# A graph kernel whose weights for the next chunk are made between the sums of the present one

## The chip, the cores and the metric

One core of a Trainium2 chip runs one program: TensorE (matrix products), VectorE, ScalarE, GpSimd and SyncE work at the same time, each through its own instructions in order, and meet at semaphores. The metric is the device time of one launch in microseconds.

## The reference

The input is a graph of 12500 nodes with 256 features and 212500 sorted edges, self loops among them. The kernel computes two layers; the change is in the first, a graph attention:

```python
h  = layernorm(x) @ W_layer.T + b_layer
a1 = h @ w_a1.T + b_a1;  a2 = h @ w_a2.T + b_a2          # one score of each node as target, as source
v  = leaky_relu(a1[row] + a2[col], 0.01)                 # per edge
m  = segment_max(v, row);  ev = exp(v - m[row])
att = ev / segment_sum(ev, row)[row]
x1 = x + segment_sum(att[:, None] * h[col], row)
```

The second layer is a mixture of four experts over `layernorm(x1)`. Its weights come from a second, smaller attention over 131072 of the edges and the self loops, which here is called the gate stage.

## The kernel before

The first graph works in steps of 128 edges, all of one block of 128 target nodes. There are 1856 steps in 64 chunks of 29 (`C = 29`). Two rings of 29 slots hold the gathered rows `h` of the edges' sources, 257 numbers each: 256 features and the source's score. GpSimd gathers them, one indirect DMA per step (L627), up to two chunks ahead: gather q waits until the sum of step q - 58 is done (L626).

One step is a product on TensorE (L1663): a 128 x 128 matrix `hot`, which sends each edge to its target with its weight, times the 128 gathered rows. ScalarE makes `hot` in two operations, `distance` (L718, two steps ahead) and the weighting (L739). VectorE adds the product into the block's sums (L1244), after multiplying these by `falls`, which corrects for a new maximum. Three PSUM banks hold products (`BANKS`), four buffers hold `hot` matrices. Each chunk, VectorE loads the numbers of 15 and then of 14 blocks into registers (L1231).

The weights of a chunk need a running maximum over its edges, within steps and from step to step and chunk to chunk. That is a chain which crosses engines: TensorE turns small tables (`turn_marks` L1635, then L1643 to L1656), VectorE scans them (`marks` L1181, `weights_of` L1189), ScalarE does the exponential and copies (L727 to L734, L743). In the kernel before, this chain stands between chunks: when the last sum of chunk c is added, VectorE does the marks and weights of chunk c + 1, and only then comes its first product. TensorE turns the marks of the next chunk after product 4, and ScalarE prepares row numbers (`rows_of`) in iteration 20.

VectorE also sorts the keys of the second graph beside the sums: before the adds named in `SORT_AT` it does one unit of that work (L1238), five a chunk; TensorE's part of the sort comes two sums later (L1668). No planner is at work: the order is that of the code, engine by engine.

Of the kernel before, what the change touches and what calls it, by code (L numbers as in the profile page):

```python
# [214 lines left out]
def program(nc, a, out, consts):  # L215
    ctx = ExitStack()
    with ctx:
# [440 lines left out]
        def _(act):  # L658
# [59 lines left out]
                act.activation(hot[:, q % HOTS, :], iota_row[:, :], ACT.Abs,  # L718
                               bias=neg_rows[:, c % 2, j:j + 1]).then_inc(apart, 1)

            act.wait_ge(marks_made, 1)
            rows_of(0)
            for q in range(AHEAD):
                distance(q)
            for c in range(CHUNKS):
                p = c % 2
                act.wait_ge(scores_turned, c + 1)  # L727
                act.activation(rings[p][:, :, D], ones_col.broadcast_to([P, C]), ACT.Identity).then_inc(ones_set, 1)
                act.wait_ge(exp_ready, c + 1)
                act.activation(EX, VM[:, 0, :], ACT.Exp).then_inc(exp_done, 1)  # L730
                act.wait_ge(weights_turned, c + 1)
                act.copy(weights[:, p, 0, :], ps_weights[:, 0:C]).then_inc(weights_kept, 1)
                act.activation(weights[:, p, 1, :], ps_weights[:, 0:C], ACT.Identity,
                               scale=-1.0).then_inc(weights_kept, 1)  # L734
                act.wait_ge(weights_kept, 2 * c + 2)
                for j in range(C):
                    q = c * C + j
                    act.wait_ge(apart, q + 1)
                    act.activation(hot[:, q % HOTS, :], hot[:, q % HOTS, :], ACT.Relu,  # L739
                                   scale=weights[:, p, 1, j:j + 1], bias=weights[:, p, 0, j:j + 1]).then_inc(hot_ready, 1)  # L740
                    if j == 0:
                        act.wait_ge(falls_turned, c + 1)
                        act.activation(falls[:, p, :], ps_weights[:, C:2 * C], ACT.Identity, bias=1.0).then_inc(falls_kept, 1)  # L743
                    if j == 20 and c < CHUNKS - 1:
                        rows_of(c + 1)
# [78 lines left out]
        def _(dve):  # L824
            done, ask = Tally(dve_done), Tally(to_turn)

            def link(ins, tally=None):

                tally = tally or done
                dve.wait_ge(tally.sem, tally.add(ins))  # L830
# [350 lines left out]
            def marks(c):  # L1181

                dve.wait_ge(marks_turned, c + 1)
                done.add(dve.tensor_scalar(brought[:, 2:3], ps_marks[:, 0:1], -1.0, None, ALU.add))
                link(dve.tensor_scalar(EB[:, 1:P + 1], ps_marks, 0.5, BIG, ALU.subtract, ALU.mult), taken)
                dve.tensor_tensor_scan(FSB[:, 1:P + 1], EB[:, 1:P + 1], EB[:, 1:P + 1], BIG, ALU.min,
                                       ALU.min).then_inc(firsts_ready, 1)

            def weights_of(c):  # L1189
# [5 lines left out]
                dve.wait_ge(resets_turned, c + 1)  # L1195
                dve.tensor_copy(resets[:, :], ps_resets).then_inc(resets_kept, 1)
                dve.wait_ge(scores_turned, c + 1)
                dve.wait_ge(firsts_ready, c + 1)
                done.add(dve.scalar_tensor_tensor(T1[:, edges], EB[:, edges], -1.0, ps_scores, ALU.mult, ALU.min))
                link(dve.tensor_tensor(v2[:, edges], ps_scores, EB[:, edges], ALU.min))  # L1200
                done.add(dve.tensor_tensor_scan(AD[:, edges], EB[:, edges], T1[:, edges], -BIG, ALU.min, ALU.max))
                link(dve.tensor_tensor_scan(MF[:, edges], EB[:, edges], v2[:, edges], -BIG, ALU.min, ALU.max), lasts)
                done.add(dve.tensor_copy(chain[:, p, 0:1], chain[:, 1 - p, C:C + 1]))
                done.add(dve.memset(AD[:, 0:1], -BIG))
                done.add(dve.tensor_tensor_scan(mm[:, ::-1], EB[:, 1:P + 2][:, ::-1], MF[:, 0:P + 1][:, ::-1], -BIG,
                                                ALU.min, ALU.max))
                dve.wait_ge(resets_kept, c + 1)
                dve.wait_ge(dve_done, done.n)
                dve.wait_ge(lasts_turned, c + 1)
                dve.tensor_tensor_scan(chain[:, p, 1:C + 1], resets[:, :], ps_lasts, chain[:, p, 0:1],  # L1210
                                       ALU.min, ALU.max).then_inc(chain_ready, 1)
                dve.wait_ge(chain_turned, c + 1)
                done.add(dve.tensor_copy(v2[:, 0:1], ps_chain[:, 1:2]))
                link(dve.tensor_copy(brought[:, 0:2], ps_chain))
                done.add(dve.scalar_tensor_tensor(AD[:, 0:P + 1], FSB[:, 0:P + 1], ca, AD[:, 0:P + 1], ALU.min, ALU.max))
                link(dve.scalar_tensor_tensor(mm, FSB[:, 0:P + 1], cm, mm, ALU.min, ALU.max))
                link(dve.tensor_tensor(VM, VM, AD[:, 0:P + 1].rearrange("p (o n) -> p o n", o=1).broadcast_to([C, 2, P + 1]), ALU.add))
                link(dve.scalar_tensor_tensor(VM, VM, 0.01, VM, ALU.mult, ALU.max))
                dve.tensor_tensor(v2, v2, mm, ALU.subtract).then_inc(exp_ready, 1)
                dve.wait_ge(exp_done, c + 1)  # L1220
                link(dve.tensor_scalar(fall, EX[:, 0:1], 1.0, None, ALU.subtract))
                dve.tensor_scalar(MF[:, edges], iota_row[0:C, :], brought[:, 2:3], fall, ALU.is_equal,
                                  ALU.mult).then_inc(falls_ready, 1)

            def add_chunk(c):

# [3 lines left out]
                for first, n in ((0, 15), (15, C - 15)):  # L1230
# [315 lines left out]
        def _(pe):  # L1546
# [81 lines left out]
                if unit in gate_turns:  # L1628
                    sort_turn(*gate_turns[unit])

            def turn_marks(c):

                if c:
                    pe.wait_ge(marks_taken, c)
                pe.transpose(ps_marks, RV[:, c * C:(c + 1) * C], ident_bf[:, :]).then_inc(marks_turned, 1)  # L1635

            pe.wait_ge(lin_copied, TILES)
            pe.wait_ge(marks_made, 1)
            turn_marks(0)
            for c in range(CHUNKS):  # L1640
                p = c % 2
                pe.wait_ge(firsts_ready, c + 1)
                pe.transpose(ps_resets, FSB[:, P:P + 1].broadcast_to([C, 2]), ident[0:C, 0:C]).then_inc(resets_turned, 1)  # L1643
                pe.wait_ge(resets_kept, c + 1)
                pe.wait_ge(rows_landed[p], 16 * C * (c // 2 + 1))
                pe.transpose(ps_scores, rings[p][:, :, D], ident[:, :]).then_inc(scores_turned, 1)
                pe.wait_ge(lasts_ready, c + 1)
                pe.transpose(ps_lasts, FT[:, 390:650].rearrange("p (v n) -> p n v", v=2)[:, P, :],
                             ident[0:C, 0:C]).then_inc(lasts_turned, 1)
                pe.wait_ge(chain_ready, c + 1)  # L1650
                pe.transpose(ps_chain, chain[:, p, 0:C], ident[0:2, 0:2]).then_inc(chain_turned, 1)
                pe.wait_ge(exp_done, c + 1)
                pe.transpose(ps_weights[:, 0:C], EX[:, 1:P + 1], ident[0:C, 0:C]).then_inc(weights_turned, 1)
                pe.wait_ge(weights_kept, 2 * c + 2)
                pe.wait_ge(falls_ready, c + 1)
                pe.transpose(ps_weights[:, C:2 * C], MF[:, 1:P + 1], ident[0:C, 0:C]).then_inc(falls_turned, 1)  # L1656
# [190 lines left out]
```

## Time and profile before

Three runs took 5057.89, 5061.30 and 5060.92 us, a median of 5060.92 us. The profiled execution has a span of 6911.7 us; of the runs' times none is its own, and it was so much slower that its stretches can't be read as those of a timed run.

| profiled execution | us |
|---|---|
| span from first to last instruction | 6911.7 |
| up to the first product of the first graph | 675.7 |
| the 64 chunks, to the end of the last add | 2952.9 |
| from there to the first hidden layer of the experts | 167.2 |
| experts and gate stage, to the end | 3115.9 |

A line of the timeline has the start, the length, engine, line of the kernel and operation, output and inputs, how many instructions were merged, and in brackets how long the engine sat idle before it and what released it. "issue" means that it waited for nothing that the profile shows, "remote" that the releaser is not known.

### The profile page before, as it was taken

How to read it: one execution, taken by the hardware profiler on the slowest of the kernel's cores; microseconds unless marked ns; L12 is line 12 of the kernel's file. 1: busy time of each engine (PE TensorE's matmuls, PEld its weight loads, DVE VectorE, ACT ScalarE, POOL GpSimd, SP SyncE). 2: the span in 40 equal slices, each digit the busy share in tenths (PEclk: the TensorE clock that was granted, in tenths of full speed). 3: DMA queues.
4: the chain of work that ended last, by engine and by line, in shares of the span. 5: the costliest groups of instructions: out<-in, count | busy, mean ns of one | idle time of the engine just before them, and what ended most of it. 6: DMA issues, size and time to landing. Idle time of an engine off the chain costs nothing.

```text
span 6911.7 us, 57628 instructions
## 1 busy us (share of the span) xinstructions
PE 3753.1 (54%) x13909; PEld 2554.0 (37%) x13909; DVE 3168.5 (46%) x7238; ACT 2519.0 (36%) x6769; POOL 2930.0 (42%) x3037
## 2 busy tenths in 40 slices
PE   1433555555555555555557225555555545548987
PEld 1222222233323233223236114344444434436765
DVE  8887455555555555444446001223333222224557
ACT  1211444444444455444454002233233322224521
POOL 0002656566556576656531763333333444440001
PEclk9766677767666677666675557777777777778988
DMA  3113333333333333333336111111111111111138
GB/s 110 57 37 76 83 81 84 81 83 83 80 81 83 81 89 89 87 80 87 84 84 230 13 13 29 24 27 27 27 39 29 24 24 26 23 24 35 39 117 304
DMA packets 270277, 478.83 MB, mean 69 GB/s; under 512 B 78347, under 2 KB 174038, under 8 KB 264332
## 3 DMA queue, kind: packets, MB, share of 16 engines
q0 software_dynamic: 128928, 271.00, 16.5%
q1 hardware_dynamic: 141036, 204.30, 8.7%
q8 instruction: 118, 1.93, 0.1%
q14 instruction: 195, 1.60, 0.1%
HBM read 363.43 MB, written 111.63 MB: 69 GB/s over the span
## 4 chain that ended last, share of the span: by engine, by line
PE 37%; DVE 22%; issue 16%; another core or an unknown queue 15%; ACT 5%; DVEq 4%; POOL 0%; DMA 0%; SPq 0%; ACTq 0%; POOLq 0%
PE ps L1663 14%; PE ps L1717 8%; PE ps L1730 8%; DVE MEM L1244 4%; DVEq L1231 3%; ACT hot L739 2%; DVE MEM L908 2%; DVE MEM L910 2%; ACT hot L718 2%; DVE MEM L1421 2%; PE ps L1693 1%; DVE MEM L921 1%; DVE MEM L922 1%; PE ps L1781 1%
## 5 line engine op out<-in xcount | busy, mean ns | idle before, releaser
L627 POOL DMA_INDIRECT MEM<-h_table,MEM x1856 | 1805.7, 973 | 1733.9 <-DVE MEM L1024 605.5
L1663 PE MATMUL ps<-MEM,hot 128*128 128x257 f32 x3712 | 1497.0, 528 | 732.6 <-ACT hot L739 380.4
L640 POOL DMA_INDIRECT MEM<-gate_table,FI x1122 | 1083.1, 965 | 1589.8 <-DVE MEM L1403 1037.8
L1244 DVE SCALAR_TENSOR_TENSOR MEM<-MEM,FI,ps 128x257 f32 x1856 | 895.3, 482 | 1312.6 <-PE ps L1663 583.5
L1663 PEld LDWEIGHTS ps<-MEM,hot 128*128 128x128 f32 x3712 | 799.8, 248 | 1368.5 <-ACT hot L739 748.1
L718 ACT ACTIVATE hot<-iota_row,FI 128x128 f32<-128x128 f32 x1856 | 735.1, 396 | 887.6 <-PE ps L1663 422.3
L1730 PE MATMUL ps<-MEM 128*128 128x256 f32 x3136 | 811.8, 409 | 216.1 <-issue 199.1
L1717 PE MATMUL ps<-MEM 128*128 128x256 f32 x3136 | 810.8, 410 | 212.3 <-issue 189.8
L739 ACT ACTIVATE hot<-hot,FI 128x128 f32<-128x128 f32 x1856 | 889.0, 479 | 2.2
L1421 DVE TENSOR_TENSOR MEM<-MEM,ps 60x128 f32 x1122 | 314.2, 280 | 1064.8 <-remote 535.6
L1717 PEld LDWEIGHTS ps<-MEM 128*128 128x128 f32 x3136 | 631.0, 205 | 335.4 <-issue 219.8
L1730 PEld LDWEIGHTS ps<-MEM 128*128 128x128 f32 x3136 | 628.0, 205 | 338.7 <-issue 230.0
L1781 PE MATMUL ps<-MEM 128*60 128x128 bf16 x1122 | 119.3, 239 | 863.0 <-DVE MEM L1421 692.9
L779 ACT ACTIVATE MEM<-ps,b_cols 128x256 f32<-128x256 f32 x784 | 313.6, 470 | 741.6 <-PE ps L1717 394.5
L808 ACT ACTIVATE MEM<-MEM 128x768 bf16<-128x768 f32 x187 | 157.6, 843 | 1095.6 <-remote 871.7
L1320 DVE TENSOR_TENSOR MEM<-ps,MEM 128x512 f32<-128x512 f32 x176 | 121.5, 690 | 885.8 <-remote 557.5
L1781 PEld LDWEIGHTS ps<-MEM 128*60 128x60 bf16 x1122 | 76.2, 115 | 949.8 <-issue 799.5
L803 ACT ACTIVATE MEM<-iota_row,FK 128x128 f32<-128x128 f32 x1122 | 348.1, 397 | 9.1 <-ACT MEM L808 0.4
L648 POOL DMA_DIRECT2D out<-MEM x48 | 34.9, 727 | 632.0 <-DVE MEM L1495 617.1
L1605 PE MATMUL ps<-ident,MEM 128*128 128x128 f32 x400 | 78.7, 374 | 213.3 <-DVE MEM L931 128.4
L1605 PEld LDWEIGHTS ps<-ident,MEM 128*128 128x128 f32 x400 | 69.9, 199 | 223.7 <-DVE MEM L931 129.8
L1643 PE MATMUL ps<-ident,FI 29*2 29x29 f32 x64 | 12.5, 195 | 254.6 <-issue 161.9
(288 smaller groups left out, 3260.9 us busy)
## 6 DMA issues: line engine op xcount, KB each, us to landing
y_rows<-MEM SPq DMA_DIRECT2D x176, 256.0 KB
MEM<-y_rows SPq DMA_DIRECT2D x44, 1024.0 KB, 6.0
MEM<-h_table,MEM POOLq DMA_INDIRECT x1856
h_table<-MEM SPq DMA_DIRECT2D x196, 128.5 KB, 2.7
MEM<-gate_table,FI POOLq DMA_INDIRECT x1122
x_rows<-MEM SPq DMA_DIRECT2D x14, 896.0 KB, 6.7
xT_tiles<-MEM SPq DMA_DIRECT2D x14, 896.0 KB, 4.3
MEM<-xT_tiles SPq DMA_DIRECT2D x98, 128.0 KB
```

Of the source, the lines that this page charges most:

```text
L627: pool.indirect_dma_start(rings[c % 2][:, j, :], None, h_table, bass.IndirectOffsetOnAxis(ap=GI.bitcast(I32)[:, q:q + 1], axis=0)).then_in ...
L640: pool.indirect_dma_start(GR[:, c % GATE_RING, j, :], None, gate_table, bass.IndirectOffsetOnAxis(ap=FI.bitcast(I32)[:, q:q + 1], axis=0)) ...
L718: act.activation(hot[:, q % HOTS, :], iota_row[:, :], ACT.Abs, bias=neg_rows[:, c % 2, j:j + 1]).then_inc(apart, 1)
L739: act.activation(hot[:, q % HOTS, :], hot[:, q % HOTS, :], ACT.Relu, scale=weights[:, p, 1, j:j + 1], bias=weights[:, p, 0, j:j + 1]).then ...
L779: act.activation(hidT[:, n % 2, f, :], ps[:, (n % 2) * 1024 + f * 256:(n % 2) * 1024 + (f + 1) * 256], ACT.Gelu, bias=b1_cols[:, 4 * (n % ...
L803: act.activation(off_rows[:, j, :], iota_row[:, :], ACT.Abs, scale=-1.0, bias=rel[:, at + j:at + j + 1]).then_inc(off_made, 1)
L1244: dve.scalar_tensor_tensor(target, target, falls[:, p, j:j + 1], ps[:, at:at + ROW], ALU.mult, ALU.add).then_inc(added, 1)
L1421: dve.tensor_tensor(target, target, ps[0:3 * CH, bank:bank + P], ALU.add).then_inc(agg_added, 1)
L1663: pe.matmul(ps[:, at:at + ROW], hot[:, q % HOTS, :], rings[p][:, j, :], start=True, stop=True).then_inc(summed, 1)
L1717: ins = pe.matmul(ps[:, (n % 2) * 1024 + f * 256:(n % 2) * 1024 + (f + 1) * 256], w1[:, k, e * HID + f * P:e * HID + (f + 1) * P], xe[:, g ...
L1730: ins = pe.matmul(ps[:, at + t * 256:at + (t + 1) * 256], hidT[:, n % 2, f, t * P:(t + 1) * P], w2[:, 4 * (n % 4) + f, :], start=f == 0, s ...
L1781: ins = pe.matmul(ps[0:3 * CH, at:at + P], parts[:, b * BATCH + j].rearrange("p k c -> p (k c)"), plain[:, b % 2, j, :], start=True, stop= ...
```

## The change

The chain of a chunk is cut into seven steps for TensorE, six for VectorE and five for ScalarE. Those of chunk 0 run ahead of the loop, those of chunk c + 1 behind fixed sums of chunk c: behind products 2, 8, 13, 17, 19, 23 and 25 on TensorE, behind adds 5, 9, 14, 18, 20 and 24 on VectorE, and in iterations 3, 14, 21, 23 and 26 on ScalarE, there after the weighting and the next `distance`. The operations are the same. The sorting points move. TensorE's first step waits for `falls_kept` of the chunk before in place of `marks_taken`.

The constants:

```diff
-SORT_AT = (3, 8, 13, 18, 23)
+SORT_AT = (1, 7, 11, 16, 26)
+PE_WEIGHTS_AT = (2, 8, 13, 17, 19, 23, 25)
+DVE_WEIGHTS_AT = (5, 9, 14, 18, 20, 24)
+ACT_WEIGHTS_AT = (3, 14, 21, 23, 26)
```

ScalarE:

```diff
+            def weight_step(c, k):
+                if k == 0:
+                    rows_of(c)
+                if k == 1:
+                    act.wait_ge(scores_turned, c + 1)
+                    act.activation(rings[p][:, :, D], ones_col.broadcast_to([P, C]), ACT.Identity).then_inc(ones_set, 1)
+                if k == 2:
+                    act.wait_ge(exp_ready, c + 1)
+                    act.activation(EX, VM[:, 0, :], ACT.Exp).then_inc(exp_done, 1)
+                if k == 3:
+                    act.wait_ge(weights_turned, c + 1)
...
+                if k == 4:
+                    act.wait_ge(falls_turned, c + 1)
+                    act.activation(falls[:, p, :], ps_weights[:, C:2 * C], ACT.Identity, bias=1.0).then_inc(falls_kept, 1)
...
                     if q + AHEAD < GNN.steps:
                         distance(q + AHEAD)
+                    if j in ACT_WEIGHTS_AT and c < CHUNKS - 1:
+                        weight_step(c + 1, ACT_WEIGHTS_AT.index(j))
```

VectorE, whose step 0 is the old `marks`, step 1 the copy of the resets, step 2 the scans within steps (it waits for the scores), step 3 the scan over steps (it waits for `lasts_turned`), step 4 the maxima and the leaky ReLU (it waits for `chain_turned`) and step 5 the falls (it waits for `exp_done`):

```diff
-            marks(0)
+            for k in range(len(DVE_WEIGHTS_AT)):
+                weight_step(0, k)
             for c in range(CHUNKS):
-                weights_of(c)
                 add_chunk(c)
-                if c < CHUNKS - 1:
-                    marks(c + 1)
...
                         dve.scalar_tensor_tensor(target, target, falls[:, p, j:j + 1], ps[:, at:at + ROW],
                                                  ALU.mult, ALU.add).then_inc(added, 1)
+                        if j in DVE_WEIGHTS_AT and c < CHUNKS - 1:
+                            weight_step(c + 1, DVE_WEIGHTS_AT.index(j))
```

TensorE, whose steps turn the marks (0), the resets (1), the scores (2), the last maxima of the steps (3), the chain's result (4), the weights (5) and the falls (6):

```diff
+                if k == 2:
+                    pe.wait_ge(resets_kept, c + 1)
+                    pe.wait_ge(rows_landed[p], 16 * C * (c // 2 + 1))
+                    pe.transpose(ps_scores, rings[p][:, :, D], ident[:, :]).then_inc(scores_turned, 1)
...
                     pe.matmul(ps[:, at:at + ROW], hot[:, q % HOTS, :], rings[p][:, j, :],
                               start=True, stop=True).then_inc(summed, 1)
-                    if j == 4 and c < CHUNKS - 1:
-                        pe.wait_ge(falls_kept, c + 1)
-                        turn_marks(c + 1)
+                    if j in PE_WEIGHTS_AT and c < CHUNKS - 1:
+                        weight_step(c + 1, PE_WEIGHTS_AT.index(j))
                     if j - 2 in SORT_AT:
                         turn_at(c, SORT_AT.index(j - 2))
```

## Rows read from the trace of the kernel before

**Rows 1.** the head of the page.

```profile
span 6911.7 us, 57628 instructions
```

**Rows 2.** stretches: length, busy us of each engine (instructions), granted clock, DMA share, GB/s.

```profile
675.70:3628.60 2952.90, 1628.11 (x4313) 875.59 (x4313) 1485.78 (x3677) 1435.42 (x4088) 1770.71 (x1822) 0.70 0.32 84
3628.60:3795.80 167.20, 116.46 (x588) 110.08 (x588) 109.66 (x346) 83.05 (x183) 17.77 (x5) 0.56 0.70 237
...
6347.30:6512.50 165.20, 155.24 (x786) 127.31 (x784) 91.36 (x242) 95.57 (x241) 0.00 (x0) 0.98 0.12 39
6512.50:6911.70 399.20, 326.93 (x1456) 262.61 (x1454) 252.46 (x597) 96.72 (x229) 36.03 (x50) 0.87 0.52 188
```

**Rows 3.** TensorE's timeline beside gathers and without (start, length, idle before).

```profile
4290.21 0.58 PE L1730 MATMUL ps<-MEM 128*128 128x256 f32 x1 [1.52 <-issue]
...
6421.50 3.72 PE L1730 MATMUL ps<-MEM 128*128 128x256 f32 x16
```

**Rows 4.** VectorE's timeline of chunk 40, with sorting units.

```profile
2560.93 0.48 DVE L1244 SCALAR_TENSOR_TENSOR MEM<-MEM,FI,ps 128x257 f32 x1 [0.21 <-DVE MEM L1244]
...
2587.03 0.48 DVE L1244 SCALAR_TENSOR_TENSOR MEM<-MEM,FI,ps 128x257 f32 x1 [2.95 <-issue]
...
2597.95 0.48 DVE L1244 SCALAR_TENSOR_TENSOR MEM<-MEM,FI,ps 128x257 f32 x1 [0.21 <-DVE MEM L1244]
```

**Rows 5.** VectorE's timeline of chunk 62, without units, and the chain behind it.

```profile
3562.88 0.48 DVE L1244 SCALAR_TENSOR_TENSOR MEM<-MEM,FI,ps 128x257 f32 x1 [0.93 <-remote]
...
3595.71 0.48 DVE L1244 SCALAR_TENSOR_TENSOR MEM<-MEM,FI,ps 128x257 f32 x1 [0.21 <-DVE MEM L1244]
3596.11 0.14 DVE L1184 TENSOR_SCALAR brought<-ps 29x1 f32<-29x1 bf16 x1
...
3596.48 0.41 DVE L1186 TENSOR_TENSOR_SCAN FI<-FI 29x128 f32<-29x128 f32 x1
...
3597.76 0.28 DVE L1199 SCALAR_TENSOR_TENSOR FI<-FI,ps 29x128 f32<-29x128 f32 x1 [0.41 <-PE ps L1646]
...
3599.11 0.41 DVE L1205 TENSOR_TENSOR_SCAN FI<-FI 29x129 f32<-29x129 f32 x1
...
3600.18 0.15 DVE L1213 COPY FI<-ps 29x1 f32<-29x1 f32 x1 [0.30 <-PE ps L1651]
...
3601.96 0.28 DVE L1219 TENSOR_TENSOR FI<-FI 29x129 f32<-29x129 f32 x1
...
3602.80 0.34 DVE L1222 TENSOR_SCALAR FI<-iota_row,brought 29x128 f32<-29x128 f32 x1
```

**Rows 6.** the page's group of the gathers.

```profile
L627 POOL DMA_INDIRECT MEM<-h_table,MEM x1856 | 1805.7, 973 | 1733.9 <-DVE MEM L1024 605.5
```

**Rows 7.** GpSimd's timeline in chunk 40 and at its end.

```profile
2588.90 1.96 POOL L627 DMA_INDIRECT MEM<-h_table,MEM  x1 [0.30 <-PE ps L1663]
...
2599.22 0.95 POOL L627 DMA_INDIRECT MEM<-h_table,MEM  x1 [0.30 <-issue]
...
2604.22 0.95 POOL L627 DMA_INDIRECT MEM<-h_table,MEM  x1 [0.31 <-issue]
```

**Rows 8.** TensorE's timeline between chunks 62 and 63.

```profile
3597.41 0.32 PE L1646 MATMUL ps<-ident,MEM 128*29 128x128 f32 x1 [0.27 <-DVE resets L1196]
...
3603.84 2.51 PE L1663 MATMUL ps<-MEM,hot 128*128 128x257 f32 x5 [0.22 <-ACT hot L739]
```

**Rows 9.** the line of the register loads: shortest, median, longest in ns.

```profile
L1231 DVEq TENSOR_LOAD <-block_row x128: 1319/2489/3412, 675.7 to 3617.6; - x128
```

**Rows 10.** ScalarE's timeline between chunks 62 and 63.

```profile
3602.28 0.31 ACT L730 ACTIVATE FI<-FI 29x129 f32<-29x129 f32 x1 [4.26 <-DVE FI L1219]
3602.98 0.18 ACT L732 COPY FI<-ps 128x29 f32<-128x29 f32 x1 [0.40 <-PE ps L1653]
...
3603.30 0.49 ACT L739 ACTIVATE hot<-hot,FI 128x128 f32<-128x128 f32 x1
```

**Rows 11.** a stretch with the first five sums of chunk 30.

```profile
2115.60:2120.06 4.46, 4.46 (x10) 3.08 (x10) 2.20 (x5) 4.26 (x13) 2.35 (x3) 0.50 0.14 36
```

More of the change, by code:

```diff
@@ L719, in distance @@
                                bias=neg_rows[:, c % 2, j:j + 1]).then_inc(apart, 1)
+            def weight_step(c, k):
+                p = c % 2
+                if k == 0:
[8 more added lines that the diff above has]
+                    act.wait_ge(weights_turned, c + 1)
+                    act.copy(weights[:, p, 0, :], ps_weights[:, 0:C]).then_inc(weights_kept, 1)
+                    act.activation(weights[:, p, 1, :], ps_weights[:, 0:C], ACT.Identity,
+                                   scale=-1.0).then_inc(weights_kept, 1)
+                if k == 4:
+                    act.wait_ge(falls_turned, c + 1)
+                    act.activation(falls[:, p, :], ps_weights[:, C:2 * C], ACT.Identity, bias=1.0).then_inc(falls_kept, 1)
             act.wait_ge(marks_made, 1)
-            rows_of(0)
+            for k in range(len(ACT_WEIGHTS_AT)):
+                weight_step(0, k)
             for q in range(AHEAD):
@@ L726, in _ @@
                 p = c % 2
[L727 to L734, printed above, removed]
                 act.wait_ge(weights_kept, 2 * c + 2)
@@ L1179, in _, with weight_step @@
             units = gate_units()
[L1181 to L1189, printed above, removed]
+            def weight_step(c, k):
                 p = c % 2
@@ L1202, in weights_of @@
[L1202 to L1221, printed above, removed]
@@ L1222, in weights_of @@
-                dve.tensor_scalar(MF[:, edges], iota_row[0:C, :], brought[:, 2:3], fall, ALU.is_equal,
-                                  ALU.mult).then_inc(falls_ready, 1)
+                if k == 0:
+                    dve.wait_ge(marks_turned, c + 1)
+                    done.add(dve.tensor_scalar(brought[:, 2:3], ps_marks[:, 0:1], -1.0, None, ALU.add))
+                    link(dve.tensor_scalar(EB[:, 1:P + 1], ps_marks, 0.5, BIG, ALU.subtract, ALU.mult), taken)
+                    dve.tensor_tensor_scan(FSB[:, 1:P + 1], EB[:, 1:P + 1], EB[:, 1:P + 1], BIG, ALU.min,
+                                           ALU.min).then_inc(firsts_ready, 1)
@@ new lines, in weight_step @@
+                if k == 1:
+                    dve.wait_ge(resets_turned, c + 1)
+                    dve.tensor_copy(resets[:, :], ps_resets).then_inc(resets_kept, 1)
+                if k == 2:
+                    dve.wait_ge(scores_turned, c + 1)
+                    dve.wait_ge(firsts_ready, c + 1)
+                    done.add(dve.scalar_tensor_tensor(T1[:, edges], EB[:, edges], -1.0, ps_scores, ALU.mult, ALU.min))
+                    link(dve.tensor_tensor(v2[:, edges], ps_scores, EB[:, edges], ALU.min))
+                    done.add(dve.tensor_tensor_scan(AD[:, edges], EB[:, edges], T1[:, edges], -BIG, ALU.min, ALU.max))
+                    link(dve.tensor_tensor_scan(MF[:, edges], EB[:, edges], v2[:, edges], -BIG, ALU.min, ALU.max), lasts)
+                    done.add(dve.tensor_copy(chain[:, p, 0:1], chain[:, 1 - p, C:C + 1]))
+                    done.add(dve.memset(AD[:, 0:1], -BIG))
+                    done.add(dve.tensor_tensor_scan(mm[:, ::-1], EB[:, 1:P + 2][:, ::-1], MF[:, 0:P + 1][:, ::-1], -BIG,
+                                                    ALU.min, ALU.max))
@@ new lines, in weight_step @@
+                if k == 3:
+                    dve.wait_ge(resets_kept, c + 1)
+                    dve.wait_ge(dve_done, done.n)
+                    dve.wait_ge(lasts_turned, c + 1)
+                    dve.tensor_tensor_scan(chain[:, p, 1:C + 1], resets[:, :], ps_lasts, chain[:, p, 0:1],
+                                           ALU.min, ALU.max).then_inc(chain_ready, 1)
+                if k == 4:
+                    dve.wait_ge(chain_turned, c + 1)
+                    done.add(dve.tensor_copy(v2[:, 0:1], ps_chain[:, 1:2]))
+                    link(dve.tensor_copy(brought[:, 0:2], ps_chain))
+                    done.add(dve.scalar_tensor_tensor(AD[:, 0:P + 1], FSB[:, 0:P + 1], ca, AD[:, 0:P + 1], ALU.min, ALU.max))
+                    link(dve.scalar_tensor_tensor(mm, FSB[:, 0:P + 1], cm, mm, ALU.min, ALU.max))
+                    link(dve.tensor_tensor(VM, VM, AD[:, 0:P + 1].rearrange("p (o n) -> p o n", o=1).broadcast_to([C, 2, P + 1]), ALU.add))
+                    link(dve.scalar_tensor_tensor(VM, VM, 0.01, VM, ALU.mult, ALU.max))
+                    dve.tensor_tensor(v2, v2, mm, ALU.subtract).then_inc(exp_ready, 1)
@@ L1637, in _ @@
             pe.wait_ge(lin_copied, TILES)
             pe.wait_ge(marks_made, 1)
-            turn_marks(0)
+            for k in range(len(PE_WEIGHTS_AT)):
+                weight_step(0, k)
             for c in range(CHUNKS):
                 p = c % 2
[L1642 to L1656, printed above, removed]
```

46 lines of the change are left out of this document (30 added, 16 removed).

## Prediction, made before the result was known

> **What bounds the kernel now.** I read the page first, then the stretches side by side, then single engines, and last the boundary between two chunks.
>
> The page gives a span of 6911.7 us, 1851 us more than the median of 5060.9 us [rows 1]. No sum may be made against the span before that difference has a place. While GpSimd issues gathers, TensorE is held: in the gate stage one matmul follows the last after 2.10 us (0.58 of work, and 1.52 idle that "issue" ended); with no gathers running, 16 such matmuls take 3.72 us [rows 3]. In the first graph every sum runs beside gathers. The timed runs cannot contain most of these stalls, so I rebuild them from undisturbed stretches. From 3628.60 to the first hidden layer at 3795.80 it is 167 us. Then 11.5 of 196 slots carry no gate work, 7.4 us each (two groups of 16 matmuls), 85 us. The stretch 6347.30 to 6512.50 holds two gate chunks in 165.2 us; sixteen of them make 1322 us. The rest takes 399 us [rows 2, 3]. That is 1973 us behind the first graph and 676 us ahead of it, so the first graph lasts about 5061 - 2649 = 2412 us in a timed run and ends at 3088, against 2953 us in the profile: 37.7 us a chunk. I give this an error of 70 us.
>
> Two paths can set a chunk.
>
> The **sums path** (VectorE's adds, then the chain of weights): from last add to last add it is 37.0 us in an undisturbed chunk with five sorting units (2560.93 to 2597.95) and 32.8 us in one without (3562.88 to 3595.71) [rows 4, 5]. The 224 units, counted in the code, end in chunk 44. So 45 x 37.0 + 19 x 32.8 = 2288 us, an end at 676 + 2288 = 2964.
>
> The **gather path**: 1856 gathers, 0.95 us each when undisturbed and 1805.7 us in all, with 0.30 us before each that nothing shortens [rows 6, 7]: 1806 + 557 = 2363 us from 629.0, if there is no break. A chunk of 29 takes 36.2 us, more where sorting lies beside it (1.96 us for the gather at 2588.90 [rows 7]). The last gather is issued at 629 + 2363 = 2992, and the last chunk follows: from its transpose of scores (3597.41) to the end of the loop (3628.60) 31.2 us [rows 2, 8]. The end is about 3023. Of the two, the gathers are the slower path, and nearer to the rebuilt 3088. GpSimd looks only 60% busy in the profile (1771 of 2953 us [rows 2]) because the stalled TensorE frees ring places late.
>
> **The change, part by part.**
>
> *Removed:* the chain between chunks. From the last add (ends 3596.19) to the first matmul (3603.84) it is 7.65 us [rows 5, 8]. VectorE works 5.6 us of it: 0.8 in step 0 (3 operations, 3596.11 to 3596.89), 0.2 in step 1, 1.8 in step 2 (7 operations, 3597.76 to 3599.52), 0.26 in step 3, 2.1 in step 4 (7 operations, 3600.18 to 3602.24), 0.5 in step 5 (2 operations, the second 3602.80 to 3603.14) [rows 5]. These same operations now stand between adds, so only what VectorE waited is won: 7.65 - 5.6 = 2.1 us. The wait for a chunk's first sum lies under the register load (1.3 to 3.4 us [rows 9]) in both kernels.
>
> *Put into waits:* an add starts 0.69 us after the last one, 0.48 of work and 0.21 of waiting [rows 4]; an inserted step fills that wait. Steps 1 and 3 fit in whole, the other four win about 0.25 each: 1.4 us. Upper gain: 3.5 us a chunk.
>
> *Added waits, steps 3 to 6.* The queues run in order, and the steps depend on each other across engines.
> - TensorE's step 4 (after matmul 19) waits for VectorE's scan after add 18, and matmul 20 stands behind it. A transpose takes about 0.3 us to the next engine [rows 5]; add 20 is then 0.3 us late.
> - ScalarE's step 2 (in iteration 21) waits for VectorE's step 4 after add 20, and the weighting of hot matrix 22 is queued behind it. From the end of step 4: 0.04, exp 0.31, weighting 0.49, 0.05 to the matmul [rows 5, 8, 10], one step of 0.69 and 0.1 to be seen, 1.7 us; add 21 hides 0.7, so 1.0 us.
> - ScalarE's step 3 (in iteration 23) waits for matmul 23 and the transpose behind it, about 0.05 + 0.56 + 0.34, then does two copies, 0.32 (3602.98 to 3603.30 [rows 10]), and only then weighting 24, which starts 1.3 to 1.7 us after weighting 23 instead of 0.69: 1.0 us.
> - Step 6 (after matmul 25) lies under the sorting unit at 26; without units it shows with 0.5 us.
>
> Together 2.3 us while a step takes 0.69. At the granted clock of 0.50 (1.2 GHz) five sums took 4.46 us, 0.89 each [rows 11]; over five or six steps that is 1 us more, 3.3. The level there is likely the lower one, since step 2 and the register load stand just before and leave TensorE idle. The trace of before shows no such interleaving; the bounds are 0 (all hidden) and 7.65 (all as today). I take 3.0, near the sum of the rows.
>
> *Sums path after:* 37.0 - 3.5 + 3.0 = 36.5 us with units, 32.8 - 3.5 + 3.5 = 32.8 without. That is won only where VectorE ends last, and it doesn't: what is late next is GpSimd, with 36.2 us and some 37 beside sorting.
>
> *Moved:* the scores of chunk c+1 are read after sum 13 of chunk c, so its 29 gathers must have landed some 16 steps sooner. In the first chunks there is no slack for that (the gathers begin only one chunk ahead), so TensorE waits there, with everything behind it; that costs nothing while GpSimd goes on. At the end it costs. From the last landing it was 31.2 us. Now chunk 62 still has 1.9 us for transpose and sum, 14 adds of 0.69 (9.7), steps 2 to 5 (3.6 net), the load at 15 (2.7: 2.95 us of idling in place of 0.21 at 2587.03 [rows 4]) and waits of 3.5: 21.4. Chunk 63 has a load of 3.4 with 0.25 around it, 28 x 0.69, a short load's 0.9 and 0.5 for the last add: 24.4. Sum 45.8, so +14 us. SP's and GpSimd's queues get no new wait, no DMA is added, and block rows still come a chunk ahead.
>
> *The sorting points* move from 3, 8, 13, 18, 23 to 1, 7, 11, 16, 26: the same units, their turns again two sums later. I take 0, with 0.2 us a chunk either way.
>
> A rule against the change, weighed: five gathers from 2599.22 to 2604.22 ran beside the weights of a chunk, whose last add began at 2597.95, at 0.94 to 0.95 us, like any other [rows 4, 7]. The Trainium skill (SBUF — State Buffer, the warning "DVE blocks DMA") says that GpSimd cannot write a DMA's descriptors while VectorE runs an operation in a two-port mode, such as a float32 copy within SBUF. By it the copy and the two scalar operations of steps 2 and 5, 0.6 us a chunk, would come on top of the gathers, 40 us in all; by the rows they cost nothing, and I follow the rows.
>
> **Sum.** +14 us in the first graph: 5061 + 14 = 5075 us. Against the profiled span the same sum would be 6926, if TensorE were held alike; since that hold hides part of the gathers' bound, the profile of after can come out otherwise.
>
> **The rivals.**
> - *The sums path sets the time* (faster): the rebuilt end of 3088 is 65 us past the gathers' 3023, which speaks for breaks between gathers; against it, the undisturbed chunks come out at 2964. From 45 x 0.5 = 22 us up to 45 x 3.5 = 157 would be won, but as long as GpSimd is no quicker outside the profile, its floor allows 65 - 14 = 51 us. I put it at 5020, 4970 to 5050.
> - *ScalarE's in-order waits cost more than they hide* (slower by far): exp and copies in iterations 21 and 23 stand in front of the weightings. If they come to 5 us instead of 3, a chunk with units takes 38.5, 1.5 more than the gathers: 45 x 1.5 = 67 us, 5128. It decides from about 3.5 us of waits.
> - *The weights lengthen the gathers*, as sorting does (1.96 us [rows 7]): 40 us, 5115 with the tail. Against it stand the five gathers at 0.95.
> - *The stalls are the kernel's own*, not the profile's: 7 us a chunk might go, over 300 us. The median forbids it, for the loop would have to last 2950 us.
>
> **How the numbers follow.** Forecast (gathers bind, 5060 to 5090) 0.48; sums path 0.34; ScalarE's waits 0.15; lengthened gathers 0.03. Under 0.2% (10 us) can't be told from no change. Half of the forecast's 0.48 lies above +10 us, nearly all the rest within 10: slower 0.24 + 0.16 = 0.40, same 0.22 + 0.05 = 0.27, faster 0.02 + 0.31 = 0.33. With the rivals the range is 4995 to 5120.
>
> **What would show it.** Right: GpSimd issues every 1.25 us and hardly ever waits for a sum, TensorE's step 2 waits for rows, the loop ends about 45 us after the last scores are read, and the adds from 18 to 26 stand 2 to 4 us further apart in all. Wrong: gathers that still wait for sums in most chunks (the sums path binds), gathers beside weights longer than 0.95 us, or chunks without units in under 36 us.

## The result: 34 us slower

Four runs of the kernel after took 5092.01 to 5095.02 us, median 5093.78; four of the kernel before took 5049.36 to 5061.30, median 5059.41. The ratio is 1.0068, with a 95% interval of 1.0055 to 1.0080: slower by 0.68%, where 0.28% was forecast.

The head of the page of after, against [rows 1]:

```profile
span 5090.7 us, 57565 instructions
```

The first profile of before was taken on a disturbed execution, so the kernel before was profiled once more (the first experiment below). Its head:

```profile
span 5060.0 us, 57628 instructions
```

This second profile is the one that after is compared with. Two stretches of each, as in [rows 2] (length; busy us and instructions of TensorE, its weight loads, VectorE, ScalarE, GpSimd; granted clock; DMA share; GB/s): from the first gather to the last add, and from the last transpose of scores to the last add. Before, second profile:

```profile
631.16:3052.23 2421.07, 1500.72 (x4333) 801.71 (x4331) 1520.59 (x3711) 1419.11 (x4098) 1818.27 (x1857) 0.79 0.40 104
3020.84:3052.23 31.39, 22.48 (x63) 11.84 (x63) 18.36 (x46) 22.22 (x62) 0.00 (x0) 0.77 0.35 112
```

After:

```profile
630.55:3084.72 2454.17, 1640.65 (x4333) 939.24 (x4331) 1476.28 (x3711) 1421.74 (x4098) 1817.47 (x1857) 0.71 0.39 103
3036.78:3084.72 47.94, 36.52 (x93) 20.40 (x93) 25.08 (x61) 32.72 (x90) 0.00 (x0) 0.69 0.37 116
```

The first graph got 33.1 us longer, 2454.2 against 2421.1; behind it both kernels take 2006 to 2008 us. Half of it is the tail, the second stretch: 47.9 against 31.4 us, +16.5. VectorE is busy 44 us less, and still everything ends later.

The other half is in the groups of the gathers, which answer to [rows 6] (busy us, mean ns | idle time before them and what ended it). Before, second profile:

```profile
L627 POOL DMA_INDIRECT MEM<-h_table,MEM x1856 | 1817.3, 979 | 1172.7 <-DVE MEM L1024 607.8 <-issue 377.3 <-PE ps L1663 187.6
```

After:

```profile
L630 POOL DMA_INDIRECT MEM<-h_table,MEM x1856 | 1816.5, 979 | 1193.1 <-DVE MEM L1037 607.2 <-issue 387.3 <-PE ps L1688 198.6
```

The wait ahead of the first gather (607.8, 607.2) isn't part of the loop. What remains is 564.9 us before, which is 1855 gaps of 0.305 us in the mean. Only one is clearly longer (1.3 us, in chunk 2, the same in both kernels): GpSimd never waited for a sum. After, it is 585.9: 21 us of waits for ring places, all in chunks 8 to 38, which have sorting units. The gathers themselves take the same time.

So the sum is: breaks between gathers +21, gathers' own time and start -1.4, last landing -3.6, tail +16.5: +32.5 us at the end of the loop (3084.7 against 3052.2). "Last landing" is the time from the end of the last gather to the reading of the last scores: 6.4 us in before (3014.43 to 3020.84), 2.8 us in after (3034.03 to 3036.78). The last gather of each, before (second profile) and then after:

```profile
3013.48 0.95 POOL L627 DMA_INDIRECT MEM<-h_table,MEM  x1 [0.30 <-issue]
3033.09 0.94 POOL L630 DMA_INDIRECT MEM<-h_table,MEM  x1 [0.30 <-issue]
```

Where the breaks come from is seen on VectorE. Its timeline in chunk 20 of after, adds 18 to 25 with the scan of step 3, and the first and last operation of step 4 (start, length, idle before):

```profile
1446.57 0.48 DVE L1260 SCALAR_TENSOR_TENSOR MEM<-MEM,FI,ps 128x257 f32 x1 [0.21 <-DVE MEM L1260]
1446.97 0.25 DVE L1224 TENSOR_TENSOR_SCAN chain<-resets,chain,ps 2x29 f32<-2x29 f32 x1
1447.26 0.48 DVE L1260 SCALAR_TENSOR_TENSOR MEM<-MEM,FI,ps 128x257 f32 x1
1448.78 0.48 DVE L1260 SCALAR_TENSOR_TENSOR MEM<-MEM,FI,ps 128x257 f32 x1 [1.03 <-PE ps L1688]
1449.18 0.14 DVE L1228 COPY FI<-ps 29x1 f32<-29x1 f32 x1
...
1450.96 0.28 DVE L1234 TENSOR_TENSOR FI<-FI 29x129 f32<-29x129 f32 x1
1451.17 0.47 DVE L1260 SCALAR_TENSOR_TENSOR MEM<-MEM,FI,ps 128x257 f32 x1
1453.39 0.48 DVE L1260 SCALAR_TENSOR_TENSOR MEM<-MEM,FI,ps 128x257 f32 x1 [1.75 <-PE ps L1688]
1454.24 0.48 DVE L1260 SCALAR_TENSOR_TENSOR MEM<-MEM,FI,ps 128x257 f32 x1 [0.38 <-PE ps L1688]
1456.45 0.48 DVE L1260 SCALAR_TENSOR_TENSOR MEM<-MEM,FI,ps 128x257 f32 x1 [1.73 <-PE ps L1688]
1457.31 0.48 DVE L1260 SCALAR_TENSOR_TENSOR MEM<-MEM,FI,ps 128x257 f32 x1
```

Three adds wait for a product, 1.03, 1.75 and 1.73 us in place of 0.21: the holes that the prediction placed at adds 20, 22 and 24. The sorting unit in front of add 26 (not shown) follows add 25. ScalarE's timeline beside it shows who is late, exp (L734) and the two copies (L737, L738) with the weightings (L755) queued behind them:

```profile
1451.27 0.31 ACT L734 ACTIVATE FI<-FI 29x129 f32<-29x129 f32 x1 [3.83 <-DVE FI L1234]
1451.49 0.48 ACT L755 ACTIVATE hot<-hot,FI 128x128 f32<-128x128 f32 x1
...
1454.37 0.18 ACT L737 COPY FI<-ps 128x29 f32<-128x29 f32 x1 [1.44 <-PE ps L1670]
1454.45 0.20 ACT L738 ACTIVATE FI<-ps 128x29 f32<-128x29 f32 x1
1454.54 0.49 ACT L755 ACTIVATE hot<-hot,FI 128x128 f32<-128x128 f32 x1
```

The waits of after in chunks 5 to 39 (us in total, times, longest) say the same of all 35 chunks. ScalarE stands 3.8 us in front of exp, 1.4 in front of the copies and 1.2 in front of the falls (L742):

```profile
ACT FI L734 <- DVE FI L1234: 132.5, 35, 4.4
...
ACT FI L737 <- PE ps L1670: 50.1, 35, 1.4
ACT FI L742 <- PE ps L1674: 40.7, 35, 1.3
```

### The profile page after: what moved, and what is told of

Read it like the earlier page. It is cut to its first block, busy times and chain, and to the rows that moved or that the text cites. A ratio compares the mean times of both kernels' runs of the same rounds, so it can differ in the third digit from the quotient of the medians.

```text
span 5090.7 us, 57565 instructions
## 1 busy us (share of the span) xinstructions
PE 3633.0 (71%) x13909; PEld 2558.8 (50%) x13909; DVE 3128.3 (61%) x7238; ACT 2503.3 (49%) x6769; POOL 2991.7 (59%) x3037
## 4 chain that ended last, share of the span: by engine, by line
PE 27%; DVE 26%; POOL 24%; issue 15%; DVEq 4%; ACT 2%; DMA 1%; SPq 0%; POOLq 0%
POOL MEM L643 22%; PE ps L1688 17%; DVE MEM L1260 6%; DVEq L1247 3%; DVE MEM L921 2%; DVE MEM L923 2%; PE ps L1754 2%; PE ps L1741 2%; POOL MEM L630 2%; PE ps L1717 1%; DVE MEM L934 1%; PE ps L1621 1%; DVE MEM L935 1%; ACT hot L755 1%; DVE MEM L1087 1%
## 5 line engine op out<-in xcount | busy, mean ns | idle before, releaser
L630 POOL DMA_INDIRECT MEM<-h_table,MEM x1856 | 1816.5, 979 | 1193.1 <-DVE MEM L1037 607.2
L1688 PE MATMUL ps<-MEM,hot 128*128 128x257 f32 x3712 | 1543.5, 548 | 638.9 <-DVE MEM L1260 403.1
L643 POOL DMA_INDIRECT MEM<-gate_table,FI x1122 | 1134.0, 1011 | 542.3 <-issue 341.6
L1688 PEld LDWEIGHTS ps<-MEM,hot 128*128 128x128 f32 x3712 | 857.5, 261 | 1116.5 <-ACT hot L755 582.5
L755 ACT ACTIVATE hot<-hot,FI 128x128 f32<-128x128 f32 x1856 | 889.4, 479 | 0.0
L1741 PE MATMUL ps<-MEM 128*128 128x256 f32 x3136 | 753.5, 395 | 22.1 <-DMA MEM<-xT_tiles 22.1
L1754 PE MATMUL ps<-MEM 128*128 128x256 f32 x3136 | 748.4, 392 | 19.0 <-ACT MEM L792 19.0
L1741 PEld LDWEIGHTS ps<-MEM 128*128 128x128 f32 x3136 | 605.5, 197 | 119.4 <-DMA MEM<-in_b 22.2
L1754 PEld LDWEIGHTS ps<-MEM 128*128 128x128 f32 x3136 | 598.4, 195 | 114.7 <-ACT MEM L792 19.8
L1621 PE MATMUL ps<-ident,MEM 128*128 128x128 f32 x400 | 82.8, 388 | 209.7 <-DVE MEM L944 127.1
L1805 PE MATMUL ps<-MEM 128*60 128x128 bf16 x1122 | 107.1, 228 | 77.1 <-DVE MEM L1437 70.9
L688 ACT COPY MEM<-ps 128x256 f32<-128x256 f32 x98 | 35.2, 359 | 249.5 <-PE ps L1592 249.5
L1592 PE MATMUL ps<-ident,MEM 128*128 128x128 f32 x196 | 45.6, 318 | 136.6 <-ACT MEM L676 136.3
```

Source lines behind the costliest of these rows:

```text
L630: pool.indirect_dma_start(rings[c % 2][:, j, :], None, h_table, bass.IndirectOffsetOnAxis(ap=GI.bitcast(I32)[:, q:q + 1], axis=0)).then_in ...
L643: pool.indirect_dma_start(GR[:, c % GATE_RING, j, :], None, gate_table, bass.IndirectOffsetOnAxis(ap=FI.bitcast(I32)[:, q:q + 1], axis=0)) ...
L1621: ins = pe.transpose(ps[:, i * P:(i + 1) * P], sort_bufs[c][:, i * P:(i + 1) * P], ident[:, :])
L1741: ins = pe.matmul(ps[:, (n % 2) * 1024 + f * 256:(n % 2) * 1024 + (f + 1) * 256], w1[:, k, e * HID + f * P:e * HID + (f + 1) * P], xe[:, g ...
L1754: ins = pe.matmul(ps[:, at + t * 256:at + (t + 1) * 256], hidT[:, n % 2, f, t * P:(t + 1) * P], w2[:, 4 * (n % 4) + f, :], start=f == 0, s ...
```

## The experiments

**A second profile of before.**

> The kernel before, unchanged, for a second profile. If the 6911.7 us of its first profile came from a disturbance, this profile should have a span near 5057 us, with the first graph ending near 3051 us (the kernel after spends 2006 us behind its first graph, and 5059 - 2 - 2006 = 3051), about 31 us after the last transpose of scores. If the long stalls of TensorE belong to the kernel itself, the span is again near 6900 us.

The span was 5060.0 us and the loop ended at 3052.2, 31.4 us after the last scores. TensorE's stalls of the first profile were not the kernel's own: the 199 us that "issue" ended in front of the matmuls of [rows 3] (L1730) there are gone. The breaks in the gathers of before were in the first profile only, too.

**The tail alone.** From chunk 46 on the chain stands between chunks again; only steps 0 and 1 (on ScalarE step 0) stay among the sums. On each engine:

```diff
-                    if j in PE_WEIGHTS_AT and c < CHUNKS - 1:
+                    if j in PE_WEIGHTS_AT and c < CHUNKS - 1 and (c + 1 < APART_FROM or j in PE_WEIGHTS_AT[0:2]):
                         weight_step(c + 1, PE_WEIGHTS_AT.index(j))
...
+                if APART_FROM <= c + 1 < CHUNKS:
+                    for k in range(2, len(PE_WEIGHTS_AT)):
+                        weight_step(c + 1, k)
```

> The kernel after up to chunk 45; from chunk 46 on the weights are again made between chunks, as before. Theory: of the 34 us lost, some 17 us are the longer way from the last landed gather to the end of the first graph (48 us in the profile of after, 31.2 us before), the other 17 us are breaks in the gathers of the earlier chunks. Then this kernel takes about 5077 us (5070 to 5083), with 31 to 33 us behind the last scores. Rival: the tail is paid elsewhere and the sums path of the earlier chunks costs all of it: then it stays at 5090 to 5098 us. Second rival: the tail costs everything, and it comes to 5060 us.

It took 5073.77 us beside 5056.35 of before, ratio 1.0034 (1.0021 to 1.0048), as the theory had it. The stretch behind the last scores:

```profile
3040.61:3071.60 30.99, 21.82 (x63) 10.19 (x63) 18.36 (x46) 22.22 (x62) 0.00 (x0) 0.83 0.34 110
```

So the tail is worth half of the loss, and the breaks, unchanged at 21 us in this kernel, the other half.

**The waits alone.** TensorE's steps 4 to 6, VectorE's step 4 and ScalarE's steps 2 to 4 (exp, copies, falls) are put later:

```diff
-PE_WEIGHTS_AT = (2, 8, 13, 17, 19, 23, 25)
-DVE_WEIGHTS_AT = (5, 9, 14, 18, 20, 24)
-ACT_WEIGHTS_AT = (3, 14, 21, 23, 26)
+PE_WEIGHTS_AT = (2, 8, 13, 17, 20, 24, 26)
+DVE_WEIGHTS_AT = (5, 9, 14, 18, 21, 24)
+ACT_WEIGHTS_AT = (3, 14, 24, 26, 27)
```

> The kernel after with steps 4, 5 and 6 of the weights put later on TensorE (20, 24, 26 in place of 19, 23, 25), step 4 on VectorE (21 in place of 20) and exp, copies and falls on ScalarE (24, 26, 27 in place of 21, 23, 26), so that none waits for one that isn't done. Theory: the in-order waits cost about 4.4 us a chunk in after (adds 19 to 26 stand that much further apart than the work between them) and with them gone the sums path falls from 38.1 to 34 or 35 us a chunk in chunks 5 to 40, below the gathers' 36.2 us; then about 17 us of breaks between gathers go, and 2 or 3 us of the tail: 5072 to 5080 us. Rival (the breaks come from the landing that TensorE's step 2 waits for, not from these waits): 5088 to 5095 us, though the adds come closer together.

It took 5077.13 us, ratio 1.0041 (1.0028 to 1.0055). Its group of gathers:

```profile
L630 POOL DMA_INDIRECT MEM<-h_table,MEM x1856 | 1828.3, 985 | 1172.7 <-DVE MEM L1037 607.8 <-issue 398.0 <-PE ps L1688 166.9
```

1172.7 - 607.8 is again 564.9 us: no breaks. TensorE now waits for rows in front of the scores, as here in chunk 14:

```profile
1203.77 0.39 PE L1660 MATMUL ps<-ident,MEM 128*29 128x128 f32 x1 [3.21 <-DMA MEM<-h_table,MEM]
```

So the waits made the breaks. The tail got shorter, too:

```profile
3028.25:3070.93 42.68, 32.63 (x93) 17.33 (x93) 25.05 (x61) 32.10 (x90) 0.00 (x0) 0.88 0.41 130
```

Of the 16.5 us that it had grown by, 5.3 went with these steps; the other 11.3 go only with the weights back between the chunks, as in the first edit. One thing was not expected: the gathers' own time rose by 11 us, 1828.3 against 1817.3. The time is inside the theory's range, but from other terms than the theory added up.

**Both edits.**

> Both of these edits together. Theory: the two costs are separate (tail 17 us, breaks 17 us) and add up, so this kernel is as quick as the gathers allow, 5055 to 5063 us, the same as before within 0.2%. Rival: both edits win the same microseconds: 5070 to 5080 us, like either alone.

It took 5069.18 us, ratio 1.0023 (1.0014 to 1.0032): better than either alone, but 6 us above the theory's 5063 and just below the rival's 5070. The tail is 31.4 us, breaks there are none; what is left are gathers of 1825.8 us, 8.5 more than in before.

**Both edits and the sorting points of before** (`SORT_AT = (3, 8, 13, 18, 23)`).

> Later steps, weights between chunks from chunk 46 on, and the sorting points of before. With a sums path of 34 us against the gathers' 37 the sorting points cost no time on the sums path; what is left is which gathers lie beside the sort's operations (1826 us of gathers in the kernel with the new points, 1817 in before). Expected 5055 to 5065 us: at best equal to before, since GpSimd's gathers (631 us, then 1817 + 566 us) and some 38 us behind the last one stay. Rival: the sums path still has a say in before, and taking it away gains: under 5050 us.

It took 5064.11 us beside 5056.82, ratio 1.0012 (1.0003 to 1.0021). Its sums keep up with the gathers (from chunk 7 to 42 the scores are read 2 to 3 us after the last gather), and yet nothing is gained: the rival's 5050 did not come. Its gathers still take 1825.0 us, so putting the sorting points back does not undo the lengthening. No version with all gathers beat the kernel before.

**The sums path by itself, before and after.** From chunk 2 on only every second row is gathered; the other rows of the ring keep what they held, so these kernels leave out half of the gathers of 62 chunks:

```diff
-                for j in range(C):
+                for j in range(0, C, 1 if c < 2 else 2):
...
-                    pe.wait_ge(rows_landed[p], 16 * C * (c // 2 + 1))
+                    pe.wait_ge(rows_landed[p], 16 * (C + (C // 2 + 1) * (c // 2)))
```

> The kernel before with 15 in place of 29 gathers in each chunk from chunk 2 on (the other rows of the ring keep what they held), so that the sums path alone sets the first graph. In the second profile of before a chunk with sorting units takes 37.8 us and one without would take 33.1 us without its waits for rows: 716 + 44 x 37.8 + 18 x 33.1 + 21 = 2996 us for the end of the loop, 56 us before the 3052 us of before, about 5004 us in all. If the sums path did not bind anywhere behind the gathers, the loop would end where it does now; if the gathers were free of cost, it could not be shorter than this sum.

> The kernel after with the same 15 gathers a chunk. Theory (the new order's in-order waits cost as much as the chain that it removes): 38.1 us a chunk with units, 33.6 us without, a start of chunk 1 at 732 us: an end at 732 + 44 x 38.1 + 18 x 33.6 + 21 = 3034 us, about 38 us later than in the kernel before with half of the gathers, 5040 us in all. Rival, the step of the prediction (sums path 36.5 us with units, 32.8 us without, against 37.0 and 32.8 us): no later than the kernel before with half of the gathers, 5000 us or less.

> The kernel with the later steps (20, 24, 26 on TensorE, 21 on VectorE, 24, 26, 27 on ScalarE) and 15 gathers a chunk. Theory: without the waits between engines the sums path is 34.2 us a chunk with units and 28.9 us without, so the loop ends at 729 + 44 x 34.2 + 18 x 28.9 + 21 = 2775 us, 220 us before that of the kernel before with half of the gathers: the order is worth that much where gathers don't bind, and the waits of after (3.9 us a chunk) throw it all away. Rival (the adds that come closer together only wait longer somewhere else on the sums path): 4950 us or more.

They took 5003.67, 5054.87 and 4793.42 us, ratios to the kernel before with all its gathers 0.9883 (0.9868 to 0.9898), 0.9983 (0.9973 to 0.9992) and 0.9464 (0.9449 to 0.9478). The first came out as expected (5004), the second 15 us above its theory, and the loop of the third ended 10 us later than its theory had it. Chunks 5 to 39 (with units) and 47 to 62 (without), from first add to first add; before with half of the gathers:

```profile
874.00:2195.23 1321.23, 834.81 (x2417) 441.28 (x2418) 875.59 (x2129) 778.55 (x2237) 515.00 (x525) 0.80 0.20 53
2448.67:2974.97 526.30, 361.18 (x1040) 189.01 (x1040) 306.86 (x801) 346.82 (x1025) 211.52 (x224) 0.81 0.24 64
```

After with half of the gathers:

```profile
890.08:2226.79 1336.71, 908.83 (x2419) 518.96 (x2419) 852.15 (x2130) 778.05 (x2238) 517.39 (x524) 0.71 0.20 52
2483.88:3024.65 540.77, 392.64 (x1039) 220.47 (x1039) 296.03 (x800) 349.10 (x1023) 212.80 (x223) 0.72 0.22 57
```

The later steps with half of the gathers:

```profile
873.64:2073.44 1199.80, 831.22 (x2419) 460.15 (x2419) 852.02 (x2130) 772.86 (x2238) 517.30 (x524) 0.83 0.22 58
2300.44:2764.29 463.85, 355.98 (x1039) 193.94 (x1039) 295.89 (x801) 345.17 (x1023) 213.92 (x223) 0.86 0.25 66
```

Per chunk that is 37.75 and 32.89 us before, 38.19 and 33.80 after, 34.28 and 28.99 with the later steps. Taking the chain out from between the chunks is worth 3.5 to 3.9 us a chunk (the move of the sorting points and a wait that is left, below, included); of the waits that the change put in its place the later steps take away 3.9 and 4.8. In before, the sums could have ended 56 us sooner (2996.4 against 3052.2), so the gathers did set its time.

**ScalarE's waits by themselves,** with half of the gathers as well. ScalarE's exp, copies and falls are put later, and with them TensorE's steps 5 and 6, which feed on them or feed them. Against the kernel after of that series:

```diff
-PE_WEIGHTS_AT = (2, 8, 13, 17, 19, 23, 25)
+PE_WEIGHTS_AT = (2, 8, 13, 17, 19, 24, 26)
-ACT_WEIGHTS_AT = (3, 14, 21, 23, 26)
+ACT_WEIGHTS_AT = (3, 14, 24, 26, 27)
```

> The kernel after with 15 gathers a chunk and only ScalarE's steps later (exp, copies and falls in iterations 24, 26, 27, TensorE's steps 5 and 6 after 24 and 26 with them); TensorE's step 4 stays after 19 and VectorE's after 20. Theory: of the 3.9 us of waits a chunk, ScalarE's two (adds 21 to 22 and 23 to 24, 1.5 us each) make 3 and TensorE's step 4 the other 0.8. Then the chunk with units falls from 38.2 to 35.1 us and the loop ends about 62 x 3 = 190 us before that of the kernel after with half of the gathers, 4860 to 4875 us in all. Rival (the wait of TensorE's step 4 starts the others, which follow from it): little is won, over 4980 us.

It took 4816.02 us, ratio 0.9519 (0.9504 to 0.9533), 239 us less than after with half of the gathers and less than theory or rival had. Adds 20 to 24 in its chunk 20:

```profile
1418.87 0.48 DVE L1260 SCALAR_TENSOR_TENSOR MEM<-MEM,FI,ps 128x257 f32 x1 [1.03 <-PE ps L1688]
1421.26 0.46 DVE L1260 SCALAR_TENSOR_TENSOR MEM<-MEM,FI,ps 128x257 f32 x1
1421.93 0.48 DVE L1260 SCALAR_TENSOR_TENSOR MEM<-MEM,FI,ps 128x257 f32 x1 [0.21 <-DVE MEM L1260]
1422.62 0.48 DVE L1260 SCALAR_TENSOR_TENSOR MEM<-MEM,FI,ps 128x257 f32 x1 [0.21 <-PE ps L1688]
1423.32 0.48 DVE L1260 SCALAR_TENSOR_TENSOR MEM<-MEM,FI,ps 128x257 f32 x1 [0.21 <-DVE MEM L1260]
```

Its chunks 5 to 39:

```profile
875.12:2084.06 1208.94, 839.28 (x2419) 466.25 (x2419) 852.12 (x2129) 775.33 (x2240) 517.95 (x525) 0.82 0.22 58
```

The holes at adds 22 and 24 are gone, the 1.03 at add 20 stays. A chunk takes 34.54 us (1208.94 / 35): ScalarE's waits cost 3.65 us of the 3.9. Add by add, in the mean of these chunks, 3.1 of it stood at adds 22 to 25, behind exp and copies, and 0.5 at adds 26 to 28, behind the falls. Moving TensorE's and VectorE's step 4 as well wins only 0.26, but that is not the price of this wait: VectorE's idle time in front of adds 20 and 21 is 1.0 us together in all three kernels. It moves to add 21 and is not taken away.

**The sorting points by themselves,** in either direction:

```diff
-SORT_AT = (3, 8, 13, 18, 23)
+SORT_AT = (1, 7, 11, 16, 26)
```

> The kernel before with the sorting points at 1, 7, 11, 16, 26 in place of 3, 8, 13, 18, 23 and nothing else. Expected: the same time within 5 us, since the units are the same and the sums wait for the gathers at the end anyway; the gathers' own 1817 us may change by a few us, as other gathers lie beside the sort's operations. Rival: the new points cost the 10 us by which the gathers are longer in the kernel with the later steps (1828 us) than in before; then 5066 to 5072 us.

> The kernel after with the sorting points of before (3, 8, 13, 18, 23) in place of 1, 7, 11, 16, 26. In before's order the new points alone made a chunk with units 0.6 us longer (38.43 against 37.81 us) and made GpSimd wait 16 us for sums. Theory: in after's order too the old points are the better ones, since a unit in front of add 23 gives ScalarE and TensorE time in which steps 5 and 6 can wait unseen: 36.5 to 37.5 us a chunk, no waits of GpSimd, and with the tail of 48 us unchanged 5070 to 5080 us. Rival: the new points were right for the new order (a unit at 26 hides step 6), and the time stays at 5090 us or rises.

Before with the new points took 5082.66 beside 5063.49 us, ratio 1.0036 (1.0023 to 1.0050); after with the old ones 5102.07 beside 5056.82, ratio 1.0085 (1.0072 to 1.0099). The first expectation fell on both sides: 19 us, where it had at most 5 and its rival 10. In the second the theory fell and the rival held. Chunks 5 to 39 of before with the new points, 38.43 us each:

```profile
877.52:2222.62 1345.10, 843.29 (x2417) 471.56 (x2418) 877.69 (x2129) 780.78 (x2237) 1016.76 (x1027) 0.77 0.39 101
```

The same chunks in the second profile of before, and in after:

```profile
875.03:2198.30 1323.27, 826.38 (x2417) 439.73 (x2418) 877.29 (x2129) 778.56 (x2237) 1011.59 (x1024) 0.81 0.39 103
890.30:2224.36 1334.06, 906.35 (x2419) 518.15 (x2419) 852.76 (x2129) 776.96 (x2238) 1003.90 (x1016) 0.71 0.38 101
```

That is 37.81 and 38.12 us a chunk. In before the new points made a chunk 0.6 us longer, and GpSimd waited 16 us: in the mean 0.34 us of it stands at adds 5 and 6, behind TensorE's marks after product 4 (as in before's own chunks without units), and nearly all the rest at adds 19 to 25. In after it is the old points that made GpSimd wait longer: its gathers' idle time in the loop is 1212.8 - 607.0 = 605.8 us, against 585.9. Adds 24 and 26 of chunk 20 of after with the old points:

```profile
1458.39 0.48 DVE L1260 SCALAR_TENSOR_TENSOR MEM<-MEM,FI,ps 128x257 f32 x1 [0.76 <-PE ps L1688]
...
1461.23 0.48 DVE L1260 SCALAR_TENSOR_TENSOR MEM<-MEM,FI,ps 128x257 f32 x1 [1.50 <-PE ps L1688]
```

The unit at 23 takes part of the hole at add 24 (0.8 us in the mean of chunks 5 to 39, 1.7 with the new points), but without a unit at 26 step 6 opens one of 1.7 us there (0.3 with it). The units belong to the order around them.

## Why the prediction was right in direction and short by 20 us

The direction was no luck: the longer tail behind the last gathers came as forecast. But the likeliest case also said that the gathers bind everywhere, and in the chunks with sorting units they did not. The size is the tail and a second part, the breaks, that was not in the sum.

- **What bounds before.** Right: the gathers. Their end was put at 2992 and was 3014.4. The gaps are 0.305 and not 0.30 us (9 us), the gathers took 1817 and not 1806 us, and they began 2 us later. They set the end of the loop, though not every chunk: a chunk with units has a sums path of 37.75 us. With 6.4 us of landing, which the sum left out, and 31.4 behind it, the gathers explain the whole of the 3052.2. The 65 us of supposed breaks, from which the rival of the sums path took its chance, were an error of the rebuilt end (3088). The 1973 us behind the first graph, part of that rebuilding, were 2008.
- **The sums path before.** 37.0 us with units was read from one chunk [rows 4], and for that chunk it holds: 37.01 in the second profile, too. But there chunks 5 to 40 take between 36.8 and 39.4 us, and with half of the gathers 35 of them have 37.75 in the mean. Without units 32.8 was forecast, 32.89 measured.
- **The gain.** 3.5 us a chunk was forecast, 3.5 to 3.9 measured where the waits are taken out but for step 4's.
- **The added waits: the step that failed.** The sum took 3.0 us a chunk. The runs show 3.9 with units and 4.8 without, step 4's wait not counted: add 20 comes 0.8 us late where 0.3 was forecast. ScalarE's exp and copies were put at 1.0 us each and make 3.1 together. Step 6 was put at nothing with the unit at 26 and at 0.5 without units; it shows with 0.5 and 1.4. The step assumed 0.79 us from the start of a matmul to its add. In chunk 20 of after, product 22 starts at 1452.02 (TensorE had idled for 2.5 us) and its add at 1453.39, 1.37 us later; in chunks 5 to 39 that is the median at adds 22 and 24. The stretch around it:

```profile
1447.00:1457.20 10.20, 6.62 (x15) 3.72 (x14) 5.09 (x17) 4.44 (x14) 7.76 (x9) 0.50 0.40 103
```

  The granted clock is 0.50, the lower of its two levels (1.2 GHz), and each wait leaves TensorE idle again. The prediction counted the lower clock with 0.2 us a sum [rows 11], but not inside the waits' own latency. Over chunks 5 to 39 of the runs with half of the gathers the clock is 0.71 with the waits and 0.83 without them.
- **What followed.** With 38.2 us instead of 36.5 the sums path is longer than the gathers of a chunk with units. These take 37.4 us in chunks 5 to 39 of before (1000.2 us of gathers and 35 x 29 gaps of 0.305). It took both errors: with 3.9 in place of 3.0 alone, the prediction's sum would give 37.4, as long as the gathers. Before was over that too, by 0.4 us. Its lag grew from 14 us between a chunk's last gather and its scores in chunk 7 to 27 us in chunk 37, but the two chunks of the ring held it, and the chunks without units gave it back. After runs near the ring's limit of 58 places from chunk 7 on (mostly 55 to 57 gathers ahead of a chunk's first product). Its lag is as long as it can be, some 10 to 13 us from last gather to scores, because the scores are read 16 sums sooner, and every further microsecond stops GpSimd.
- **The rivals.** The second, ScalarE's waits, is what came on top: it was to decide from 3.5 us of waits, and the waits cost 21 us in breaks. It was only seen as an alternative to the tail, though the two add up. The sums path of the first rival was refuted by the kernel before with half of the gathers, where it ends 56 us sooner.
- **The tail.** 45.8 us against 31.2 was forecast, 47.9 against 31.4 measured, from the reading of the last scores.
- **The sorting points.** Taken as 0 with 0.2 us a chunk; in before's order they cost 0.6. In after's they are the better ones, by the unit at 26, so this error does not add to the result.
- **Weights beside gathers.** The gathers took 1817.3 us before and 1816.5 after: no lengthening, so the 40 us by the rule of the Trainium skill (SBUF — State Buffer, the warning "DVE blocks DMA") did not come. With the waits removed they took 8 to 11 us more. Leaving the adds out and going by the VectorE operation that lay longest beside each lengthened gather, in the kernel with later steps and all gathers some 7 of its 11 us are beside the sort's two-input operations, as at [rows 7], and some 5 beside the scans and two-input operations of the weights. Many of these gathers lie longer beside an add than beside either, and no run took these apart, so the cause stays open.

## What to carry to other kernels

Before shortening a path, find what would be late next and by how much: here a path 3.5 us a chunk shorter was worth nothing, because the gathers bind, and the steps that were moved forward lengthened the end. A step of another engine's chain that is put into a busy in-order queue stops that queue until its input comes. Here exp one iteration behind its input's add and the copies in the same iteration as theirs left holes of 3.1 us a chunk; with both three iterations later there were none (other distances were not tried). Price such a wait with the latencies at the clock of a stretch that has waits: with them the granted clock of chunks 5 to 39 was 0.71, without them 0.83. Take durations of whole groups, not of one chunk, and when two mechanisms can hold at once, add them.

## What was not expected of the hardware

The same kernel before left one profile of 6911.7 us and one of 5060.0 us, while its timed runs took 5045 to 5069 us. In the first, TensorE was held beside gathers [rows 3]; the gathers themselves were alike (1805.7 and 1817.3 us in all). What held it there no run shows. Stretches of a profile that is so far from the timed runs are not those of a timed run.

The last landing in before takes 3.6 us longer than in after. SyncE's first six loads of `x` for the next stage, 896 KB each, start at 3011.21 in before, beside it, and at 3059.94 in after, behind it. The landing takes 5.4 to 7.6 us in the five kernels with all gathers where these loads start before the last gather ends (the second profile of before among them), and 2.8 to 3.0 in the three where they start later. But the five are also those that make the last weights between chunks, so that the loads are the cause is not shown.
